# Order and size of the first loads in a gated cross-attention block: token rows ahead of the second key half, the first values in two halves around the queries

## The chip, the cores and the metric

The kernel runs on one Trainium2 chip, on all 8 of its NeuronCores, each with its own batch element. The metric is the device time of the slowest core in microseconds (us). A core has TensorE (PE; PEld is its weight load), VectorE (DVE), ScalarE (ACT), GpSimd (POOL) and SyncE (SP), which here issues nearly all loads; 16 DMA engines carry them.

## The reference, cut to what matters

```python
def _L0_xattn_ref(hidden_states, key_value_states, attention_mask, position_bias, ln_weight, w_q, w_k, w_v, w_out):
    x = _rmsnorm(hidden_states, ln_weight)
    h_q = (x @ w_q.T).reshape(b, lq, H, DH)                  # 32 heads of 128, D = 512
    h_k = (key_value_states @ w_k.T).reshape(b, lk, H, DH)
    h_v = (key_value_states @ w_v.T).reshape(b, lk, H, DH)
    score = jnp.einsum('bqhd,bkhd->bhqk', h_q, h_k) + position_bias[None]
    score = jax.nn.softmax(jnp.where(m, score, -jnp.inf), axis=-1)
    attn = jnp.einsum('bhqk,bkhd->bqhd', jnp.where(m, score, 0.0), h_v).reshape(b, lq, H * DH)
    return hidden_states + attn @ w_out.T
...
x = x + jnp.tanh(g_xattn[0]) * _L0_xattn_ref(_layernorm(x), ctx_4096, mask, ...)
x = x + jnp.tanh(g_ffn[0]) * _L0_ffn_ref(_layernorm(x), ...)   # base matmul 512x512 plus two of eight LoRA experts
```

One core computes this for 128 tokens and 128 context rows, all in float32.

## The kernel before, in words

The 32 heads are worked through in 8 groups of 4. A group needs four weight blocks of 1 MiB (keys, queries, values, output), each 128 partitions by 4 chunks of 512 columns. They go through a ring of 8 slots, the tile `raw`; SP issues the loads in the order in which its code stands, and the later ones wait until a slot is free. The loads of the whole kernel go out on one queue.

PE works in an order written out by hand. The function `stationary` makes keys or queries with the weights as the stationary operand, 4 chunks times 4 heads: 16 matmuls, which the trace shows as 32 records, two to a matmul (in the text: 32 passes). The function `values` has the context as the stationary operand and 512 columns a matmul. Some blocks are split into an upper part by ACT (`upper`) and a lower part by DVE (`lower_piece`), and three matmuls of the parts make the product (`three_passes`). Of the first group's values, chunks 0 and 1 are read from `raw` directly, as the list `UNSPLIT` says, and chunks 2 and 3 are split.

At the start PE does, in this order: 8 warm-up matmuls on zeros (`keep_clock`); the keys of group 0 (`stationary(KEY, 0)`), which wait for the first half of the key block at chunk 0 and for its second half at chunk 2; four transposes of the normalised tokens `xs`; values chunks 0 and 1; the queries of group 0; values chunk 2; the score products; values chunk 3; then group 1, and so on. `xs` comes from a short chain behind the load of the tokens `x_sb`: two statistics instructions on DVE, a few on POOL, one on DVE.

At the end, PE forms the mean of the new tokens with two small matmuls (`ps_mean`), the first when the left half of `x1` is there and the second when the right half is; each is followed by two transposes of `x1`. Behind them stand filler matmuls of the identity (`keep_clock`), then the router and LoRA product (`ps_lora`), then the base product. One filler stands between the first pair of transposes and the second mean matmul, five behind the last transposes.

The lines named in the text, of the kernel before: L222 is a load of a whole block, L228 of a bias, L234 of a half block, L239 of the tokens; L315 `upper`, L419 `lower_piece`; L581 `keep_clock`, L598 `stationary`, L604 `three_passes`, L619 the unsplit values, L636 transposes, L746 the mean, L758 the router and LoRA product.

Of the kernel before, what the change touches and what calls it, by code (L numbers as in the profile page):

```python
# [20 lines left out]
W = GH * P  # L21
# [10 lines left out]
KEY, QUERY, VALUE, OUTPUT, BASE = range(5)  # L32
BLOCKS = [(kind, 0) for kind in (KEY, QUERY, VALUE)]
# [3 lines left out]
AT = {block: n for n, block in enumerate(BLOCKS)}  # L37
# [4 lines left out]
QUARTERED = 3  # L42
# [19 lines left out]
def split_count(n, piece):  # L62

    return sum((k, i) <= (n, piece) and (k, i) not in UNSPLIT for k in SPLIT for i in range(PIECES[k]))


def flamingo_block(nc, x, ctx_t, mask, small, bias, w_k, w_q, w_v, w_o, w_base, w_lora, w_up, b_base, out):
    weights = {KEY: w_k, QUERY: w_q, VALUE: w_v, OUTPUT: w_o}
    stack = ExitStack()
    with stack:  # L70
        def sb(name, shape, dt=F32):
            return stack.enter_context(nc.sbuf_tensor(name, shape, dt))

        def sem(name):
            return stack.enter_context(nc.semaphore(name))

        ident = sb("ident", [P, P])
# [22 lines left out]
        raw = sb("raw", [P, RAW_RING, DC, W])  # L100
# [32 lines left out]
        ps_k, ps_q, ps_v, ps_s, ps_pt, ps_at, ps_o, ps_qt = [  # L133
            stack.enter_context(nc.psum_tensor(f"bank{n}", [P, W], F32)) for n in range(8)]
# [7 lines left out]

        ctx_in, x_in, small_in, mask_in = sem("ctx_in"), sem("x_in"), sem("small_in"), sem("mask_in")
        raw_in = [sem(f"raw_in{n}") for n in range(RAW_RING)]
        first_half_in = sem("first_half_in")
        bias_in = [sem(f"bias_in{n}") for n in range(2)]
        lora_in, up_in, bb_in = sem("lora_in"), sem("up_in"), sem("bb_in")

# [42 lines left out]
        def wait_loaded(engine, n):  # L191

            engine.wait_ge(raw_in[n % RAW_RING], 16 * (n // RAW_RING) + 16)
# [10 lines left out]
        block = stack.enter_context(nc.Block())  # L204

        @block.sync
        def _(sp):
            def load(n):
                kind, g = BLOCKS[n]
                before = n - RAW_RING  # L210
                if before >= 0:
                    if before == AT[VALUE, 0]:

                        sp.wait_ge(block_used, before + 1)
                    elif before in SPLIT:

                        sp.wait_ge(lower_ok, split_count(before, PIECES[before] - 1))
                    else:

                        sp.wait_ge(block_used, before + 1)  # L220
                whole = w_base if kind == BASE else weights[kind][g]
                sp.dma_start(raw[:, n % RAW_RING, :, :], whole.rearrange("p (c n) -> p c n", n=W)).then_inc(raw_in[n % RAW_RING], 16)  # L222

            def load_bias(g):
                if g >= 2:

                    sp.wait_ge(bm_ok, g - 1)
                sp.dma_start(bias_sb[:, g % 2, :, :], bias[g, :, :, :]).then_inc(bias_in[g % 2], 16)  # L228

            def load_first_keys(half, done):  # L230

                own = slice(half * DC // 2, half * DC // 2 + DC // 2)
                src = w_k[0][:, W * own.start:W * own.stop].rearrange("p (c n) -> p c n", n=W)
                sp.dma_start(raw[:, 0, own, :], src).then_inc(done, 16)  # L234

            sp.dma_start(ctx_raw[:, :, :], ctx_t).then_inc(ctx_in, 16)
            load_first_keys(0, first_half_in)
            load_first_keys(1, raw_in[0])
            sp.dma_start(x_sb[:, :], x).then_inc(x_in, 16)  # L239
            sp.dma_start(small_sb[:, :], small).then_inc(small_in, 16)  # L240
            sp.dma_start(mask8[:, :], mask).then_inc(mask_in, 16)

            for n in (AT[VALUE, 0], AT[QUERY, 0], *range(QUARTERED, len(BLOCKS))):
                load(n)
                kind, g = BLOCKS[n]
                if kind == (QUERY if g == 0 else VALUE if g == 1 else KEY):
                    load_bias(g)
                    if g == BB_WITH:
                        sp.dma_start(bb[:, :], b_base).then_inc(bb_in, 16)
            sp.dma_start(lora_w[:, :, :].rearrange("p c n -> p (c n)"), w_lora).then_inc(lora_in, 16)  # L250
            sp.dma_start(up_w[:, :], w_up).then_inc(up_in, 16)

            sp.wait_ge(y_ok, 1)
            sp.dma_start(out[:, HALVES[0]], y_sb[:, HALVES[0]]).then_inc(stored, 16)
            sp.wait_ge(stored, 16 * len(HALVES))
# [322 lines left out]
        def _(pe):  # L578
            def keep_clock(n, bank, tile):
                for _ in range(n):  # L580
                    pe.matmul(bank[:, 0:P], tile[:, :], tile[:, :], start=True, stop=True)  # L581
# [20 lines left out]
            def three_passes(dst, left, right, first, last):  # L602
                for n, (a, b) in enumerate(((0, 0), (0, 1), (1, 0))):
                    mm = pe.matmul(dst, left[a], right[b], start=first and n == 0, stop=last and n == 2, skip_group_check=True)  # L604
                return mm

            def wait_split(n, c):
                if c % (DC // PIECES[n]) == 0:
                    pe.wait_ge(lower_ok, split_count(n, c * PIECES[n] // DC))

            def right(n, c):
                return split[:, slot(n), 0, c, :], split[:, slot(n), 1, c, :]

            def values(g, own):
                n = AT[VALUE, g]
                for c in own:
                    if (n, c * PIECES[n] // DC) in UNSPLIT:
                        wait_loaded(pe, n)
                        pe.matmul(ps_v[:, :], ctx_raw[:, c, :], raw[:, n % RAW_RING, c, :], start=c == 0, stop=False,  # L619
                                  skip_group_check=True)  # L620
                        continue
                    wait_split(n, c)
                    mm = three_passes(ps_v[:, :], (ctx_hl[:, 0, c, :], ctx_hl[:, 1, c, :]), right(n, c), c == 0, c == DC - 1)
                if c == DC - 1:
                    mm.then_inc(block_used, 1)
# [8 lines left out]
            def transposes(dst, src, done, part=(0, GH)):  # L634
                for k in range(*part):
                    last = pe.transpose(dst[:, cols(k)], src[:, cols(k)], ident[:, :])  # L636
                last.then_inc(done, 1)
# [56 lines left out]
            for n in range(2):  # L694
                transposes(ps_xt[n], xs, xt_ps, PAIRS[n])
            values(0, (0, 1))
            stationary(QUERY, 0)

            pe.wait_ge(ctx_lo_ok, 1)
            values(0, (2,))  # L700
            score_products(0)
            values(0, (3,))
            for g in range(1, G):
                stationary(KEY, g)
# [38 lines left out]
            for n in range(2):  # L743

                pe.wait_ge(x1_ok, n + 1)
                mm = pe.matmul(ps_mean[:, 0:P], total[:, n:n + 1].to_broadcast([P, P]), mean_ident[:, :], start=n == 0, stop=n == 1,  # L746
                               skip_group_check=True)
                if n == 1:
                    mm.then_inc(mean_ps, 1)
                transposes(ps_x1t[n], x1, x1t_ps, PAIRS[n])  # L750
                if n == 0:
                    keep_clock(1, ps_qt, ident)
            keep_clock(5, ps_qt, ident)
            pe.wait_ge(lora_in, 16)
            for c in range(DC):
                if c % 2 == 0:
# [56 lines left out]
def build_program(shapes):  # L813

    nc = bass.Bass("TRN2", target_bir_lowering=False)
    args = {name: nc.dram_tensor(f"in_{name}", shape, dt, kind="ExternalInput").ap() for name, (shape, dt) in shapes.items()}
    args["out"] = nc.dram_tensor("out_y", (P, D), F32, kind="ExternalOutput").ap()
    flamingo_block(nc, **args)
    return nc
# [15 lines left out]
```

## Time and profile before

| | us |
|---|---|
| median of 3 runs (lowest, highest) | 145.56 (145.28, 145.74) |
| the profiled execution, its own time | 145.59 |
| its span on the slowest core, core 7 | 144.1 |
| spans of the eight cores, 0 to 7 | 143.1, 143.1, 143.2, 143.0, 144.0, 142.7, 142.7, 144.1 |

On core 7 the engines are busy for these shares of the span: PE 93%, DVE 61%, ACT 58%, POOL 10%. The span runs from the first instruction to the last of a core; the profiled execution's own time is 1.49 us longer than the longest span. In the page's forty slices PE is busy for 5, 5, 7 and 3 tenths in the first four, and for nine tenths or more from the fifth to the last but one; the granted TensorE clock is half in the fifth slice (14.4 to 18.0 us) and full in all others. So what is not full on PE lies in the first 15 us and in the last slice.

### The profile page before, as it was taken

What the parts mean: (1) busy time and instruction counts of PE and PEld (TensorE: products, weight loads), DVE (VectorE), ACT (ScalarE), POOL (GpSimd) and SP (SyncE); (2) the same over time, 40 slices, a digit from 0 to 9 for tenths busy, and PEclk for the clock granted to TensorE, in tenths of its full rate; (3) what the DMA queues carried; (4) which work ended last, traced back from release to release, by engine and by line L of the source; (5) the groups of instructions that cost most, each with busy time, mean ns of one, the idle gap of its engine ahead of it and who ended that gap; (6) DMA issues with size and microseconds to landing.
All of it is one profiled execution on the core that took longest, in us unless ns stands there. A gap on an engine that the chain in (4) does not pass through costs nothing.

```text
span 144.1 us, 2650 instructions; the slowest of 8 cores (142.7 to 144.1 us)
## 1 busy us (share of the span) xinstructions
PE 133.9 (93%) x871; PEld 118.3 (82%) x871; DVE 87.3 (61%) x130; ACT 83.5 (58%) x164; POOL 14.9 (10%) x35
## 2 busy tenths in 40 slices
PE   5573999999999999999999999999999999999992
PEld 5562398998898889888988898889888999868981
DVE  0012723338668768766776867685769416999762
ACT  0500901777297759674958396829772766894410
POOL 3005030030200030002100120003000300000200
PEclk9999599999999999999999999999999999999999
DMA  3999999999999999999999999999999980000002
GB/s 98 225 249 318 312 353 334 348 335 361 334 332 341 344 332 341 324 370 318 305 284 321 344 346 339 344 325 330 357 357 346 337 294 9 0 0 5 0 0 73
DMA packets 7357, 38.48 MB, mean 267 GB/s; under 512 B 1072, under 2 KB 1328, under 8 KB 3248
## 3 DMA queue, kind: packets, MB, share of 16 engines
q1 hardware_dynamic: 7200, 38.18, 80.0%
q8 instruction: 7, 0.11, 0.3%
q10 hardware_dynamic: 144, 0.13, 0.3%
q14 instruction: 6, 0.05, 0.1%
HBM read 38.05 MB, written 0.26 MB: 266 GB/s over the span
## 4 chain that ended last, share of the span: by engine, by line
PE 83%; DMA 7%; DVE 2%; SPq 2%; issue 2%; ACT 2%; DVEq 0%; ACTq 0%
PE bank L604 38%; PE bank L598 25%; DMA raw<-in_w_v 7%; PE bank L648 5%; PE bank L636 5%; PE bank L659 5%; PE bank L619 3%; PE bank L581 1%; ACT split L315 1%; PE bank L758 1%; DVE split L425 1%; DVE y_sb L575 1%; SPq L234 1%; PE bank L775 0%; PE bank L746 0%
## 5 line engine op out<-in xcount | busy, mean ns | idle before, releaser
L419 DVE TENSOR_TENSOR split<-raw,split 128x1024 fp32r<-128x1024 f32 (+1 forms) x42 | 48.6, 1196 | 10.8 <-ACT split L315 10.7
L315 ACT ACTIVATE split<-raw 128x1024 fp32r<-128x1024 f32 (+1 forms) x44 | 43.4, 1029 | 0.0
L598 PEld LDWEIGHTS bank<-ctx_raw,raw 128*128 128x128 f32 x256 | 29.8, 192 | 3.4 <-issue 2.8
L598 PE MATMUL bank<-ctx_raw,raw 128*128 128x128 f32 x256 | 30.2, 275 | 2.5 <-DMA raw<-in_w_k 2.5
L604 PE MATMUL bank<-split,ctx_hl 128*128 128x512 f32 x90 | 24.6, 408 | 0.0
L604 PE MATMUL bank<-split,at_hl 128*128 128x512 f32 x84 | 20.9, 393 | 0.0
L273 POOL TENSOR_TENSOR bm<-bias_sb,mneg 128x512 f32<-128x512 f32 x8 | 10.4, 1298 | 87.9 <-DVE nmax L447 75.2
L604 PEld LDWEIGHTS bank<-split,at_hl 128*128 128x128 f32 x84 | 15.6, 188 | 3.4
L333 ACT ACTIVATE p_sb<-p_sb,nmax 128x128 f32<-128x128 f32 x32 | 12.5, 391 | 10.1 <-DVE nmax L447 10.1
L604 PEld LDWEIGHTS bank<-split,ctx_hl 128*128 128x128 f32 x90 | 15.8, 189 | 2.7
L604 PE MATMUL bank<-split,x_hl 128*128 128x512 f32 x60 | 15.2, 403 | 0.0
L604 PEld LDWEIGHTS bank<-split,x_hl 128*128 128x128 f32 x60 | 10.9, 188 | 2.3
L598 PEld LDWEIGHTS bank<-xt,raw 128*128 128x128 f32 x96 | 11.2, 193 | 1.1 <-issue 1.1
L598 PE MATMUL bank<-xt,raw 128*128 128x128 f32 x96 | 11.4, 275 | 0.0
L325 ACT ACTIVATE v_sb<-bank 128x512 f32<-128x512 f32 x8 | 4.7, 593 | 9.2 <-PE bank L604 9.2
L444 DVE TENSOR_TENSOR p_sb<-bank,bm 128x512 f32<-128x512 f32 (+1 forms) x9 | 5.6, 627 | 6.2 <-PE bank L648 6.2
L659 PEld LDWEIGHTS bank<-pt_sb,v_sb 128*128 128x128 f32 x64 | 8.2, 191 | 1.2 <-issue 0.7
L648 PEld LDWEIGHTS bank<-kt_sb,qt_sb 128*128 128x128 f32 x64 | 8.2, 191 | 1.2 <-issue 0.5
L454 DVE RECIPROCAL rinv<-sums 128x4 f32<-128x4 f32 (+1 forms) x9 | 1.6, 173 | 12.5 <-ACT p_sb L333 12.5
L659 PE MATMUL bank<-pt_sb,v_sb 128*128 128x128 f32 x64 | 8.7, 277 | 0.3 <-ACT pt_sb L325 0.3
L648 PE MATMUL bank<-kt_sb,qt_sb 128*128 128x128 f32 x64 | 8.6, 277 | 0.1
L325 ACT ACTIVATE kt_sb<-bank 128x512 f32<-128x512 f32 x8 | 4.7, 594 | 4.6 <-PE bank L598 4.6
(100 smaller groups left out, 117.7 us busy)
## 6 DMA issues: line engine op xcount, KB each, us to landing
raw<-in_w_v SPq DMA_DIRECT2D x8, 1024.0 KB, 19.9
raw<-in_w_q SPq DMA_DIRECT2D x8, 1024.0 KB, 18.4
raw<-in_w_o SPq DMA_DIRECT2D x8, 1024.0 KB, 20.2
raw<-in_w_k SPq DMA_DIRECT2D x7, 1024.0 KB, 17.6
bias_sb<-in_bias SPq DMA_DIRECT2D x8, 256.0 KB, 17.6
raw<-in_w_k SPq DMA_DIRECT2D x2, 512.0 KB, 6.0
raw<-in_w_base SPq DMA_DIRECT2D x1, 1024.0 KB, 15.9
lora_w<-in_w_lora SPq DMA_DIRECT2D x1, 272.0 KB, 17.0
```

The costliest lines, as they stand in the source:

```text
L273: pool.tensor_tensor(bm[:, g % 2, :, :], bias_sb[:, g % 2, :, :], spread, ALU.add).then_inc(bm_ok, 1)
L315: act.activation(part_of(n, piece, 0), raw_of(n, piece), ACT.Copy).then_inc(base_upper_ok if n == AT[BASE, 0] else upper_ok, 1)
L325: act.activation(dst, src, ACT.Copy).then_inc(done, 1)
L333: last = act.activation(p_sb[:, cols(k)], p_sb[:, cols(k)], ACT.Exp, bias=nmax[:, k:k + 1], accum_out=sums[:, k:k + 1])
L419: ve.tensor_tensor(part_of(n, piece, 1), raw_of(n, piece), part_of(n, piece, 0).bitcast(F32), ALU.subtract).then_inc(lower_ok, 1)
L444: ve.tensor_tensor(p_sb[:, own], ps_s_of[n][:, own], bm[:, g % 2, heads, :].rearrange("p h k -> p (h k)"), ALU.add).then_inc(scored, 1)
L598: mm = pe.matmul(dst[:, cols(h)], raw[:, n % RAW_RING, c, cols(h)], tokens[:, c, :], start=c == 0 and h == 0, stop=c == DC - 1 and h == GH ...
L604: mm = pe.matmul(dst, left[a], right[b], start=first and n == 0, stop=last and n == 2, skip_group_check=True)
L619: pe.matmul(ps_v[:, :], ctx_raw[:, c, :], raw[:, n % RAW_RING, c, :], start=c == 0, stop=False, skip_group_check=True)
L636: last = pe.transpose(dst[:, cols(k)], src[:, cols(k)], ident[:, :])
L648: last = pe.matmul(ps_s_of[n][:, cols(h)], qt_sb[:, cols(h)], kt_sb[:, cols(h)], start=True, stop=True)
L659: last = pe.matmul(ps_at_of[n][:, cols(h)], v_sb[:, cols(h)], pt_sb[:, cols(h)], start=True, stop=True)
```

## The change

The loads of the first group go out in another order, and the first value block is loaded in two halves of 512 KB with a semaphore each. Tokens go ahead of the second half of the keys; the first half of the values comes next, then the whole query block, then the second half of the values, then the bias of group 0. The matmuls on the unsplit value chunks 0 and 1 wait for the first half only; the split of chunks 2 and 3 waits, as before, for the block's ring semaphore, which the second half now raises. From group 1 on the order of the loads is the same.

At the end, the filler that stood between the first transposes and the second mean matmul moves behind the last transposes. There are six fillers before and six after, so the words "one filler pair less" hold for that place alone.

```diff
-        first_half_in = sem("first_half_in")
+        first_half_in, first_values_in = sem("first_half_in"), sem("first_values_in")
...
-            def load_first_keys(half, done):
+            def load_half(block, n, half, done):
 
                 own = slice(half * DC // 2, half * DC // 2 + DC // 2)
-                src = w_k[0][:, W * own.start:W * own.stop].rearrange("p (c n) -> p c n", n=W)
-                sp.dma_start(raw[:, 0, own, :], src).then_inc(done, 16)
+                src = block[:, W * own.start:W * own.stop].rearrange("p (c n) -> p c n", n=W)
+                sp.dma_start(raw[:, n, own, :], src).then_inc(done, 16)
 
             sp.dma_start(ctx_raw[:, :, :], ctx_t).then_inc(ctx_in, 16)
-            load_first_keys(0, first_half_in)
-            load_first_keys(1, raw_in[0])
+            load_half(w_k[0], 0, 0, first_half_in)
             sp.dma_start(x_sb[:, :], x).then_inc(x_in, 16)
+            load_half(w_k[0], 0, 1, raw_in[0])
...
-            for n in (AT[VALUE, 0], AT[QUERY, 0], *range(QUARTERED, len(BLOCKS))):
+            load_half(w_v[0], AT[VALUE, 0], 0, first_values_in)
+            load(AT[QUERY, 0])
+            load_half(w_v[0], AT[VALUE, 0], 1, raw_in[AT[VALUE, 0]])
+            load_bias(0)
+            for n in range(QUARTERED, len(BLOCKS)):
                 load(n)
                 kind, g = BLOCKS[n]
-                if kind == (QUERY if g == 0 else VALUE if g == 1 else KEY):
+                if kind == (VALUE if g == 1 else KEY):
...
-                        wait_loaded(pe, n)
+                        pe.wait_ge(first_values_in, 16)
...
-                if n == 0:
-                    keep_clock(1, ps_qt, ident)
-            keep_clock(5, ps_qt, ident)
+            keep_clock(6, ps_qt, ident)
```

On SP, from the program's start, the loads stood in this order before (`raw` is the weight ring; `in_w_k`, `in_w_v` and `in_w_q` are the keys, values and queries in memory; 128x1024 is half a block):

```order
L236 DMA ctx_raw<-in_ctx_t 128x512
L234 DMA raw<-in_w_k 128x1024 x2
L239 DMA x_sb<-in_x 128x512
L240 DMA small_sb<-in_small 128x6
L241 DMA mask<-in_mask 128x128
L222 DMA raw<-in_w_v 128x2048
L222 DMA raw<-in_w_q 128x2048
L228 DMA bias_sb<-in_bias 128x512
L222 DMA raw<-in_w_k 128x2048
```

Of the changed kernel, the same place on SP:

```order
L236 DMA ctx_raw<-in_ctx_t 128x512
L234 DMA raw<-in_w_k 128x1024
L238 DMA x_sb<-in_x 128x512
L234 DMA raw<-in_w_k 128x1024
L240 DMA small_sb<-in_small 128x6
L241 DMA mask<-in_mask 128x128
L234 DMA raw<-in_w_v 128x1024
L222 DMA raw<-in_w_q 128x2048
L234 DMA raw<-in_w_v 128x1024
L228 DMA bias_sb<-in_bias 128x512
L222 DMA raw<-in_w_k 128x2048
```

The tokens have moved past half of the keys, the queries past half of the values; the last row, the keys of group 1, has the same bytes ahead of it as before.

On PE, near the program's end, before (`bank` is a PSUM bank, `total` the row sums of the new tokens, `x` the new tokens, `ident` alone the fillers):

```order
L746 MATMUL bank<-mean_ident,total 128x128
L636 MATMUL bank<-ident,x 128x128 x2
L581 MATMUL bank<-ident 128x128
L746 MATMUL bank<-mean_ident,total 128x128
L636 MATMUL bank<-ident,x 128x128 x2
L581 MATMUL bank<-ident 128x128 x5
L758 MATMUL bank<-lora_w,x1t 128x136 x4
```

Of the changed kernel, the same place on PE:

```order
L750 MATMUL bank<-mean_ident,total 128x128
L640 MATMUL bank<-ident,x 128x128 x2
L750 MATMUL bank<-mean_ident,total 128x128
L640 MATMUL bank<-ident,x 128x128 x2
L585 MATMUL bank<-ident 128x128 x6
L760 MATMUL bank<-lora_w,x1t 128x136 x4
```

One filler has left the place ahead of the second mean matmul and stands with the five others.

## Rows read from the trace of the kernel before

**Rows 1.** All cores: span and mean granted TensorE clock of a core.
```profile
core 1: 143.1 us, clock 1.000
core 2: 143.2 us, clock 0.999
...
core 4: 144.0 us, clock 0.988
core 5: 142.7 us, clock 1.000
...
core 7: 144.1 us, clock 0.988
```

**Rows 2.** Timeline, PE, core 7: start, duration, what, [idle before, releaser].
```profile
6.40 2.02 PE L598 MATMUL bank<-ctx_raw,raw 128*128 128x128 f32 x16 [1.48 <-DMA raw<-in_w_k]
9.44 2.02 PE L598 MATMUL bank<-ctx_raw,raw 128*128 128x128 f32 x16 [1.01 <-DMA raw<-in_w_k]
13.66 0.63 PE L636 MATMUL bank<-ident,xs 128*128 128x128 f32 x4 [2.21 <-DVE xs L466]
14.59 3.65 PE L619 MATMUL bank<-raw,ctx_raw 128*128 128x512 f32 x4 [0.30 <-DMA raw<-in_w_v]
18.04 3.77 PE L598 MATMUL bank<-xt,raw 128*128 128x128 f32 x32
21.57 0.94 PE L604 MATMUL bank<-split,ctx_hl 128*128 128x512 f32 x3
```

**Rows 3.** Timeline, PE, core 4: queries and the next values.
```profile
17.94 3.81 PE L598 MATMUL bank<-xt,raw 128*128 128x128 f32 x32 [1.39 <-DMA raw<-in_w_q]
21.50 0.94 PE L604 MATMUL bank<-split,ctx_hl 128*128 128x512 f32 x3
```

**Rows 4.** Timeline, PE, core 1: keys, queries, next values.
```profile
8.62 6.53 PE L598 MATMUL bank<-ctx_raw,raw 128*128 128x128 f32 x32 [3.39 <-DMA raw<-in_w_k]
...
17.14 3.73 PE L598 MATMUL bank<-xt,raw 128*128 128x128 f32 x32
20.63 0.94 PE L604 MATMUL bank<-split,ctx_hl 128*128 128x512 f32 x3
```

**Rows 5.** DMA, core 7, loads issued at 2.44, 4.89, 7.41 us; last: us to landing.
```profile
x_sb<-in_x SPq DMA_DIRECT2D x1, 256.0 KB, 7.8
...
raw<-in_w_q SPq DMA_DIRECT2D x1, 1024.0 KB, 12.7
...
raw<-in_w_k SPq DMA_DIRECT2D x1, 1024.0 KB, 13.8
```

**Rows 6.** DMA, core 4, first values, issued at 4.71 us.
```profile
raw<-in_w_v SPq DMA_DIRECT2D x1, 1024.0 KB, 8.5
```

**Rows 7.** DMA, core 1, tokens, issued at 2.44 us.
```profile
x_sb<-in_x SPq DMA_DIRECT2D x1, 256.0 KB, 8.1
```

**Rows 8.** Timeline, ACT and DVE, core 7: the split of value chunks 2 and 3.
```profile
16.82 1.14 ACT L315 ACTIVATE split<-raw 128x512 fp32r<-128x512 f32 x2
17.54 1.29 DVE L419 TENSOR_TENSOR split<-raw,split 128x512 fp32r<-128x512 f32 x2 [0.21 <-ACT split L315]
```

**Rows 9.** Windows, core 7: stretch, length, PE busy (count), granted clock, DMA share, GB/s.
```profile
16.00:18.00 2.00, 2.00 (x3) 0.50 1.01 326
```

**Rows 10.** Timeline, core 7, the last part: PE and DVE.
```profile
133.64 0.08 DVE L524 DVE_READ_ACCUMULATOR x<-bank,tg,acc 128x1 f32 x1
133.91 0.39 PE L581 MATMUL bank<-ident 128*128 128x128 f32 x2
134.14 0.39 PE L746 MATMUL bank<-mean_ident,total 128*128 128x128 f32 x2
134.58 1.28 PE L581 MATMUL bank<-ident 128*128 128x128 f32 x10
135.07 0.76 DVE L533 TENSOR_TENSOR x1t<-bank,mean_sb 128x256 f32<-128x256 f32 x2 [0.43 <-ACT mean_sb L325]
135.69 1.11 PE L758 MATMUL bank<-lora_w,x1t 128*128 128x136 f32 x8
```

## The prediction

> **What bounds the kernel now.** I read four views. The list of cores comes first, since the metric is the slowest core: cores 7 and 4 stand at 144.1 and 144.0 us, core 2 at 143.2, core 1 at 143.1, core 5 at 142.7 [rows 1]. So nothing that helps only cores 4 and 7 can be worth more than 144.1 - 143.2 = 0.9 us.
>
> The second view is PE's timeline on three cores. The reader should look at one landmark in it, the start of value chunk 2, which follows the queries of group 0. It stands at 21.57 us on core 7, 21.50 on core 4 and 20.63 on core 1 [rows 2 to 4]. Subtracted from the spans this leaves 122.53, 122.50 and 122.47 us: the rest of the program takes the same time on a late and on an early core. All of the spread between these cores is made before the landmark, and a microsecond won there is a microsecond of the span, at least down to where an early core now stands.
>
> Next, what sets the landmark on each core. On core 4 PE stands idle for 1.39 us ahead of the queries, until their weights land [rows 3]. On core 7 it is idle for 1.48 and 1.01 us ahead of the two key halves, for 2.21 us until the tokens are normalised, and for 0.30 us until the values land; then the two value matmuls (4 passes) take 3.45 us to the start of the queries, at a granted clock of 0.50, the lower of the two levels, 1.2 GHz [rows 2, 9]. On core 1 PE waits once, for the first key half, until 8.62 us, and then never again up to the landmark: the keys alone run to about 15 us, 6.5 us for 32 passes, where the same 32 passes of the queries take 3.5 (17.14 to 20.63) [rows 4]. Core 1 is bound by PE, cores 4 and 7 by loads.
>
> The third view is the landings. On core 7 tokens land at 2.44 + 7.8 = 10.24 us, queries at 4.89 + 12.7 = 17.59, the keys of group 1 at 7.41 + 13.8 = 21.21 [rows 5]. The queue was issued far ahead of this, so a load's landing is set by the bytes ahead of it. The fourth view is the end (below).
>
> **The loads, part by part.** Landings after the change follow from landings before by counting bytes in the queue, up to and with the load itself.
>
> - Second key half: context, first half, tokens, second half have the same bytes as before up to the tokens, so it lands where the tokens did: 10.24 us on core 7 (before about 9.4), 2.44 + 8.1 = 10.54 on core 1 [rows 2, 5, 7]. On core 1 it is needed after 16 of the 32 passes, at 8.62 + 3.25 = 11.9 us, so it costs nothing, with 1.3 us in hand. On core 7 the idle time ahead of it grows from 1.01 to about 1.9 us.
> - Tokens: they land halfway between the old landings of the two key halves, on core 7 about (6.3 + 9.4) / 2 = 7.8 us. From landing to the transposes it was 13.66 - 10.24 = 3.42 us, so these could start at 11.3. They then wait for the keys instead, which end at 10.3 + 2.0 = 12.3. The 2.21 us of idle time go.
> - First half of the values: halfway between tokens and old values, on core 7 (10.24 + 14.45) / 2 = 12.3 us (14.45 is the end of the wait of PE at 14.59), before the transposes end at about 12.8. The two matmuls then run from 12.8 to 16.3 at the lower level (3.45 us as before), or to 14.5 at the higher (half of that).
> - Queries: exactly half of the values have gone from ahead of them, so they land halfway between the old values and the old queries. Core 7: (14.45 + 17.59) / 2 = 16.0. Core 4: values at 4.71 + 8.5 = 13.2, queries about 17.8, so 15.5, or 16.5 if the slow part of that stretch all lies ahead of them [rows 3, 6]. The queries then start at about 16.3 on core 7. On core 4 they start when PE is free, 17.94 - 1.39 = 16.55.
> - Second half of the values: lands where the queries did, 17.6 us on core 7. The split of one chunk takes 1.14 / 2 = 0.57 us on ACT and 1.29 / 2 = 0.65 on DVE, with small steps between [rows 8]: chunk 2 is ready at about 17.7 + 0.6 + 0.1 + 0.7 = 19.1, chunk 3 0.65 us later, behind the score products. PE wants chunk 2 when the queries end, 16.3 + 3.5 = 19.8 at the earliest. Covered by 0.7 us on core 7; if that cover went, PE would wait in order, and the scores, ACT's copy of them and DVE's reductions behind it.
> - Bias of group 0 and keys of group 1: the same bytes ahead as before. SP issues one load more, so what follows is issued some 0.5 us later. Between issue and landing lie 13.8 us of queue, which hide it. Keys of group 1 land at 21.2 and are wanted at 23.4 on core 1; a core that comes 1 us earlier than now wants them at 22.4.
>
> So the landmark moves to about 16.3 + 3.5 = 19.8 on core 7 and 16.55 + 3.56 = 20.1 on core 4, and stays at 20.63 on core 1. Cores 1 and 2 are now the last, with 143.1 and at most 143.2 us. Term of the loads: 143.2 - 144.1 = -0.9 us. Its bounds: 0 if the queries of core 7 or 4 land no earlier than now; -1.4 if the cores that now end at 143.1 were also to come down to core 5's 142.7.
>
> **The filler.** PE does the same work between the first mean matmul and the LoRA product, so the latter starts at 135.69 again if PE never waits. The second mean matmul moves from 134.14 to 133.91, the place of the filler. It needs the right half's sum, which DVE has at 133.64 + 0.08 = 133.72. Elsewhere an engine started 0.15 us after its releaser's end (16.82 + 0.57 to 17.54) [rows 8], so 133.87, and the weight load ahead of the matmul wants it some 0.1 us sooner: 0 to 0.1 us of waiting. The mean is 0.15 to 0.2 us earlier for ACT and DVE, whose x1t (135.07, two of 0.38) came just before the LoRA product. But this product stands behind all six fillers, so nothing comes back [rows 10]. Bounds 0 and +0.1; I take +0.05.
>
> Sum, against the profiled execution: 145.59 - 0.9 + 0.05 = 144.74 us. The 1.49 us outside its span are taken as fixed. That execution lies 0.03 above the median of the runs, so I forecast 144.7.
>
> **Rivals.**
>
> Clock, slower. On a core whose first keys come as early as on core 7, the idle stretch ahead of the second key half grows to 1.9 us. The rows show that on core 7 the granted clock was at its lower level at 16 to 18 us, after 1.01 and 2.21 us of idle time with 2 us of work between [rows 2, 9]. If the clock now falls after the longer gap, the second 16 passes take 3.25 us (half of core 1's keys), to 13.6, transposes to 14.5, values 3.45 to 18.0, and queries at the higher level end at 21.5: core 7 is as late as now, no change. From there on, each microsecond longer at the lower level adds half of one. With half of the queries slow too, 1.5 us more: 147.0. For it: the longer gap. Against: on core 7 the queries were fast again, 3.5 us, after 3.45 us of slow work, and here continuous work would begin 6 us ahead of them. The Trainium skill, "TensorE: Matmul & The Clock Gate", section "HAM oscillation — how this bites in real kernels", says that waits for DMA between bursts of matmuls let the array fall back to the half clock, so that the next burst starts cold. The trace agrees at 14.6 us of core 7. By that rule alone the new gap would be paid for just as the old one is.
>
> No change. The queries' landing may not follow the bytes: on core 4 the values landed at 13.2 and the queries 4.6 us later, although core 7 took only 3.1 us for the same bytes. If the slow part is bound to that time of the run and not to the bytes, the queries land at 17.5 or so again. Core 4 would keep 143.9, or 145.4 with the rest; core 7's landmark would be 17.6 + 0.1 + 3.5 = 21.2, or 145.2. Together with the clock case that just reaches 21.5: about 145.4. Against: the order of landings was the order of issue throughout.
>
> Better than forecast. The cores bound by PE now end at 142.7 to 143.2, by how long their keys run slow. In an execution in which all are like core 5 the time is 142.7 + 1.49 + 0.05 = 144.2.
>
> That the change does not do what it says holds for the filler alone: six stay. Its price is in the sum.
>
> **How the numbers follow.** Forecast, 0.58: 144.7, its own range 144.4 to 145.0. Better, 0.10: 144.2. No change, 0.23: 145.4. Slower, 0.09: 147.0. What a measurement can tell from no change is 0.3%, 0.44 us: faster means below 145.12, slower above 146.0. So faster 0.68, same 0.23, slower 0.09. The range takes in the better case and most of no change, 144.1 to 145.6.
>
> **What would show it.** Right: on every core PE's idle time ahead of the transposes is gone or small; the queries start without a wait of over 0.3 us on cores like 4; the landmark's spread over the cores shrinks to 19.8 to 20.7 us, and landmark to end stays at 122.5; the slowest core is one whose keys start late and run for about 6 us with no idle time behind them. Wrong: a core with value matmuls of about 0.9 us a pass; queries landing at 17.5 or later; a wait of PE for the split of value chunk 2; a distance from landmark to end above 122.6 (group 1 then waits for loads, or the end lost time). At the end, LoRA matmuls that start later than 114.2 us after the landmark would show the filler's term.

## The result, and the profile after

The changed kernel takes 147.25 us, median of 4 runs (147.08 to 147.57), against 145.55 us (145.28 to 145.74) before. The ratio is 1.0121 with a 95% interval of 1.0097 to 1.0145: slower by 1.2%, where 144.7 us had been forecast and 144.1 to 145.6 given as the range. (The ratios in this text leave disturbed executions out.)

The list of cores after, span and mean granted TensorE clock:

```profile
core 0: 145.3 us, clock 1.000
core 1: 143.8 us, clock 1.000
core 2: 144.4 us, clock 1.000
core 3: 142.6 us, clock 0.986
core 4: 143.6 us, clock 1.000
core 5: 145.7 us, clock 1.000
core 6: 144.1 us, clock 1.000
core 7: 144.6 us, clock 0.999
```

Core 5, before one of the two earliest at 142.7 [rows 1], is now the last. PE's timeline of that core after (start, duration, what, [idle before, releaser]):

```profile
8.81 6.03 PE L602 MATMUL bank<-ctx_raw,raw 128*128 128x128 f32 x32 [3.59 <-DMA raw<-in_w_k]
14.68 0.60 PE L640 MATMUL bank<-ident,xs 128*128 128x128 f32 x4
15.11 1.88 PE L623 MATMUL bank<-raw,ctx_raw 128*128 128x512 f32 x4
16.98 3.81 PE L602 MATMUL bank<-xt,raw 128*128 128x128 f32 x32
20.55 0.95 PE L608 MATMUL bank<-split,ctx_hl 128*128 128x512 f32 x3
...
32.41 1.64 PE L608 MATMUL bank<-split,ctx_hl 128*128 128x512 f32 x6 [0.48 <-DVE split L423]
...
43.89 3.05 PE L608 MATMUL bank<-split,x_hl 128*128 128x512 f32 x12 [0.77 <-DVE split L423]
...
47.34 1.13 PE L663 MATMUL bank<-pt_sb,v_sb 128*128 128x128 f32 x8 [0.40 <-ACT pt_sb L329]
48.66 0.63 PE L640 MATMUL bank<-ident,q_sb 128*128 128x128 f32 x4 [0.20 <-ACT q_sb L329]
49.05 1.64 PE L608 MATMUL bank<-split,ctx_hl 128*128 128x512 f32 x6
```

The reader should see two things. On this core the start is as the prediction wanted it: no wait of PE between the first keys and the landmark (the start of value chunk 2), which stands at 20.55 us. But from the landmark to the end the core takes 145.7 - 20.55 = 125.15 us, where it was 122.5 on all cores compared before [rows 1 to 4]. Over the eight cores this distance was 122.4 to 122.6 us before and is 122.4 to 125.2 after. The time is lost in groups 1 and 2, which no step of the prediction expected: PE waits for split values and split queries. What those wait for stands on ACT, same core:

```profile
29.29 2.00 ACT L319 ACTIVATE split<-raw 128x1024 fp32r<-128x1024 f32 x2 [0.23 <-DMA raw<-in_w_v]
...
41.36 2.00 ACT L319 ACTIVATE split<-raw 128x1024 fp32r<-128x1024 f32 x2 [0.66 <-DMA raw<-in_w_q]
...
45.06 1.06 ACT L319 ACTIVATE split<-raw 128x1024 fp32r<-128x1024 f32 x1 [1.69 <-DMA raw<-in_w_v]
```

ACT waits for the loads of values 1, queries 2 and values 2 and hands the wait on. In the windows of this core PE is busy for less than the whole stretch in three places (columns: stretch, length, PE busy, granted clock, DMA share, GB/s):

```profile
30.00:34.00 4.00, 3.52 (x26) 1.00 1.01 304
...
42.00:46.00 4.00, 3.23 (x20) 1.00 0.99 330
46.00:50.00 4.00, 3.41 (x21) 1.00 1.01 338
50.00:60.00 10.00, 10.00 (x67) 1.00 0.99 343
```

That is 0.48 + 0.77 + 0.59 = 1.84 us of idle time as the profile books it. By starts, the whole loss is there: the same core before had its landmark and the values of group 2 here:

```profile
20.22 0.94 PE L604 MATMUL bank<-split,ctx_hl 128*128 128x512 f32 x3
...
46.07 1.65 PE L604 MATMUL bank<-split,ctx_hl 128*128 128x512 f32 x6
```

46.07 - 20.22 = 25.85 us before, 49.05 - 20.55 = 28.50 after: 2.65 us, all of 125.15 - 122.5. From there to 100 us PE is full again.

The queue shows where it began. Landings on core 5 after, for loads issued at 5.49, 6.21 and 6.90 us, last column us to landing:

```profile
raw<-in_w_v SPq DMA_DIRECT2D x1, 512.0 KB, 8.6
...
raw<-in_w_q SPq DMA_DIRECT2D x1, 1024.0 KB, 10.5
...
raw<-in_w_v SPq DMA_DIRECT2D x1, 512.0 KB, 11.5
```

The queries land at 6.21 + 10.5 = 16.7 us. They are past half of the values now, and yet come no earlier (16.4 us on this core before). The rate of the queue on core 2 shows why; the same windows before:

```profile
10.00:12.00 2.00, 2.00 (x11) 1.00 1.03 415
12.00:14.00 2.00, 2.00 (x15) 1.00 1.01 315
...
16.00:18.00 2.00, 1.62 (x9) 1.00 1.06 293
```

and after:

```profile
10.00:12.00 2.00, 2.00 (x12) 1.00 1.18 264
12.00:14.00 2.00, 2.00 (x15) 1.00 0.96 254
...
16.00:18.00 2.00, 1.62 (x9) 1.00 1.04 418
```

The DMA engines are as busy as before (share about 1), but while the first value half passes they move 264 GB/s in place of 415; when the second half passes, it is the other way round. Averaged over the eight cores, each number from that row of each core (Ka, Kb: key halves of group 0; Va, Vb: value halves of group 0, V: the whole block; K1, V1, K2: blocks of the later groups):

| GB/s at | 10-12 | 12-14 | 14-16 | 16-18 | 18-20 | 20-24 | 24-28 |
|---|---|---|---|---|---|---|---|
| before | 384 | 325 | 298 | 322 | 341 | 330 | 345 |
| after | 282 | 281 | 345 | 423 | 382 | 313 | 324 |

| landing, us | Ka | tokens | V or Va | queries | Vb | K1 | V1 | K2 |
|---|---|---|---|---|---|---|---|---|
| before | 8.2 | 10.6 | 13.5 | 16.8 | | 20.9 | 27.6 | 34.2 |
| after | 8.9 | 9.8 | 13.4 | 16.8 | 18.2 | 21.8 | 28.8 | 35.7 |

Half of the values lands when all of them had landed. The queries gain nothing, Ka loses 0.7 us, and everything behind is late by 0.9 us at first and 1.5 us by the keys of group 2.

Rate times time says more. From 10 to 14 us the changed kernel falls behind by 0.29 MB a core, but from 14 to 20 us it makes up 0.38 MB: the dip itself is repaid. What stays lost lies ahead of 10 us, 0.26 MB (105, 125 and 327 GB/s at 0 to 5, 5 to 7.5 and 7.5 to 10 us against 114, 178 and 353 before), and from 20 to 28 us, 0.15 MB. At about 340 GB/s the balance at 28 us, 0.33 MB, is 1 us of queue.

### The profile page after: what moved, and what is told of

Same layout as the page of the kernel before. It is cut to its first block, busy times and chain, and to the rows that moved or that the text cites. A ratio compares the mean times of both kernels' runs of the same rounds, so it can differ in the third digit from the quotient of the medians.

```text
span 145.7 us, 2651 instructions; the slowest of 8 cores (142.6 to 145.7 us)
## 1 busy us (share of the span) xinstructions
PE 135.1 (93%) x871; PEld 119.9 (82%) x871; DVE 89.0 (61%) x130; ACT 83.9 (58%) x164; POOL 15.4 (11%) x35
## 4 chain that ended last, share of the span: by engine, by line
PE 61%; DMA 24%; SPq 5%; ACT 3%; issue 3%; DVE 2%; POOL 1%; ACTq 0%; DVEq 0%; POOLq 0%
PE bank L608 32%; DMA raw<-in_w_v 16%; PE bank L602 15%; DMA bias_sb<-in_bias 8%; PE bank L640 4%; PE bank L652 4%; PE bank L663 3%; SPq L234 2%; SPq L241 1%; ACT split L319 1%; POOL bm L277 1%; PE bank L585 1%; SPq L222 1%; PE bank L760 1%; DVE split L429 1%
## 5 line engine op out<-in xcount | busy, mean ns | idle before, releaser
L423 DVE TENSOR_TENSOR split<-raw,split 128x1024 fp32r<-128x1024 f32 (+1 forms) x42 | 50.4, 1235 | 14.8 <-ACT split L319 14.7
L602 PEld LDWEIGHTS bank<-ctx_raw,raw 128*128 128x128 f32 x256 | 31.9, 204 | 4.4 <-issue 3.9
L602 PE MATMUL bank<-ctx_raw,raw 128*128 128x128 f32 x256 | 32.1, 287 | 3.6 <-DMA raw<-in_w_k 3.6
L608 PE MATMUL bank<-split,at_hl 128*128 128x512 f32 x84 | 20.9, 394 | 0.0
L277 POOL TENSOR_TENSOR bm<-bias_sb,mneg 128x512 f32<-128x512 f32 x8 | 10.9, 1360 | 89.3 <-DVE nmax L451 75.6
L608 PEld LDWEIGHTS bank<-split,at_hl 128*128 128x128 f32 x84 | 15.5, 188 | 3.5 <-issue 0.2
L608 PE MATMUL bank<-split,x_hl 128*128 128x512 f32 x60 | 15.3, 403 | 0.8 <-DVE split L423 0.8
```

Of the source, the lines that this page charges most:

```text
L277: pool.tensor_tensor(bm[:, g % 2, :, :], bias_sb[:, g % 2, :, :], spread, ALU.add).then_inc(bm_ok, 1)
L423: ve.tensor_tensor(part_of(n, piece, 1), raw_of(n, piece), part_of(n, piece, 0).bitcast(F32), ALU.subtract).then_inc(lower_ok, 1)
L602: mm = pe.matmul(dst[:, cols(h)], raw[:, n % RAW_RING, c, cols(h)], tokens[:, c, :], start=c == 0 and h == 0, stop=c == DC - 1 and h == GH ...
```

## The experiments

Two theories stood after this. Theory A: the value halves around the queries slow the queue. Theory B: the order is at fault, tokens (or queries) moved past other loads. Two more came with the later runs. Theory C: the cut rows are what is slow, since a half block takes 4 KB of each 8 KB row. Theory D: the order or the time is, wherever the halves lie. Every kernel was timed beside the kernel before.

**The parts one by one.** First the filler alone:

```diff
-                if n == 0:
-                    keep_clock(1, ps_qt, ident)
-            keep_clock(5, ps_qt, ident)
+            keep_clock(6, ps_qt, ident)
```

> Only the filler moves; the loads are those of before. Theory of the slower start of the queue: the end costs 0.0 to 0.1 us, so 145.5 to 145.7. Rival, the filler's place: if the 1.7 us were lost at the end, this kernel shows them, about 147.2.

Measured: ratio 1.0022 (0.9993 to 1.0050). No loss that can be told from none, so the 1.2% is not at the end.

Then the tokens alone:

```diff
-            load_first_keys(1, raw_in[0])
             sp.dma_start(x_sb[:, :], x).then_inc(x_in, 16)
+            load_first_keys(1, raw_in[0])
```

> Only the tokens move ahead of the second key half. Theory A (half blocks around the queries slow the queue): the first key half still lands later, by up to 0.7 us, as in the changed kernel (mean over the cores 8.9 us in place of 8.2), but the queue has caught up by 20 us and groups 1 and 2 do not wait: 145.3 to 146.0. Theory B (the tokens ahead cost it, since the first keys land later and everything behind them): most of the 1.7 us, 146.5 to 147.3.

Measured: 1.0033 (1.0009 to 1.0057), inside what theory A named for it. Ka lands at 8.8 us in the mean and V1 at 28.8, so it is late where the changed kernel is, but the rates at 10 to 14 us are 411 and 345 GB/s, and K2 lands at 34.8 in place of 35.7. A small loss, a quarter of the whole.

Then the values around the queries alone, tokens and fillers as before:

```diff
-            for n in (AT[VALUE, 0], AT[QUERY, 0], *range(QUARTERED, len(BLOCKS))):
+            load_half(w_v[0], AT[VALUE, 0], 0, first_values_in)
+            load(AT[QUERY, 0])
+            load_half(w_v[0], AT[VALUE, 0], 1, raw_in[AT[VALUE, 0]])
+            load_bias(0)
+            for n in range(QUARTERED, len(BLOCKS)):
```

> Only the values are loaded in halves around the queries; tokens and filler as before. Theory A: the queue moves about 280 GB/s a core at 10 to 14 us in place of 325 to 384, the values of groups 1 and 2 come late and PE waits for them: 146.5 to 147.3. Theory B: about the time of before, 145.2 to 145.8, with the queries landing 1 us earlier.

Measured: 1.0104 (1.0061 to 1.0147), nearly the whole loss. Rates at 10 to 14 us are 228 and 289 GB/s, then 429 and 413 at 16 to 20; K2 lands at 35.9 us. Theory B's time and its earlier queries (they land at 17.0) did not come. Its core 2, where PE waits in group 1:

```profile
33.80 1.63 PE L608 MATMUL bank<-split,ctx_hl 128*128 128x512 f32 x6 [1.15 <-DVE split L423]
```

Last the cut alone: the two halves one right behind the other, ahead of the queries:

```diff
             load_half(w_v[0], AT[VALUE, 0], 0, first_values_in)
+            load_half(w_v[0], AT[VALUE, 0], 1, raw_in[AT[VALUE, 0]])
             load(AT[QUERY, 0])
-            load_half(w_v[0], AT[VALUE, 0], 1, raw_in[AT[VALUE, 0]])
```

> The values are loaded in halves, one right behind the other, ahead of the queries: the order of bytes is that of before, only the cut is new. If the cut itself slows the queue: 146.3 to 147.3, as with the halves around the queries. If it is the place of the queries or of the bias among them: 145.3 to 145.8, as before.

Measured: 1.0033 (1.0000 to 1.0066). Neither of the two expectations: the cut costs a third of what it costs with the queries between. The dip is there with this order too: in the one execution that was traced, of 148.43 us against a median of 145.96, the rates are 257 and 247 GB/s at 7.5 to 12 us and 380 and 390 at 12 to 16. Here the fast stretch comes ahead of the queries. This run left both theories standing; the next one parts them.

**The cut taken away, the order kept.** The changed kernel, with the first value block laid out by the host so that each half is one piece of memory. The halves, their sizes, their order and their waits are the same:

```diff
+        w[0] = w[0].reshape(P, 2, DC * W // 2).transpose(1, 0, 2).reshape(P, DC * W)
...
+                    src = block[half * P // 2:half * P // 2 + P // 2, :].rearrange("q (t c n) -> (q t) c n", t=2, n=W)
```

> The changed kernel, but each half of the first value block lies in one piece in memory (the host lays it out so), where it was every other 4 KB of an 8 KB row. Theory C (the cut rows are what is slow: a load of every other 4 KB takes the DMA engines almost as long as whole rows): the queue moves over 320 GB/s a core at 10 to 14 us in place of 282, groups 1 and 2 do not wait or by 0.3 us at most: 145.2 to 146.2. Theory D (the order, queries between the halves, is what is slow, wherever the halves lie): 146.7 to 147.5, rates as in the changed kernel.

Measured: 0.9994 (0.9972 to 1.0016). Theory C. The windows of core 2 in this kernel:

```profile
10.00:12.00 2.00, 2.00 (x11) 1.00 1.11 424
12.00:14.00 2.00, 2.00 (x11) 1.00 0.90 317
...
16.00:18.00 2.00, 2.00 (x10) 1.00 0.98 306
```

The dip and the burst are gone; the means over the cores at 10 to 14 us are 405 and 330 GB/s. The queries now land at 15.6 us and Va at 12.6 in the mean, both earlier by about an us, as counting bytes had said (15.1 and 12.0 by the means above), and at 20 to 28 us the rates are 331 and 341 GB/s, no longer 313 and 324. So the order was not at fault, nor the size: e2 has the same loads ahead and the whole value block, and its 411 and 345 GB/s are hardly more. The Trainium skill, "DMA: Bandwidth & Descriptors", section "Measured (HBM→SBUF, 128 partitions, SWDGE, issued from GpSimd)", advises batches of at least 1 MiB for a good rate; for loads of SP behind a full queue these runs do not bear that out, 405 GB/s with halves of 512 KB against 411 with the whole block of 1 MiB.

The time, though, only came back to that of before. Two limits took the place of the old one. On core 7 the second half is split too late (PE, DVE, POOL):

```profile
16.20 3.73 PE L607 MATMUL bank<-xt,raw 128*128 128x128 f32 x32
18.93 1.27 POOL L282 TENSOR_TENSOR bm<-bias_sb,mneg 128x512 f32<-128x512 f32 x1 [4.52 <-DMA bias_sb<-in_bias]
18.97 2.38 DVE L428 TENSOR_TENSOR split<-raw,split 128x512 fp32r<-128x512 f32 x2 [1.29 <-ACT split L324]
20.89 0.93 PE L613 MATMUL bank<-split,ctx_hl 128*128 128x512 f32 x3 [0.96 <-DVE split L428]
```

PE waits 0.96 us for chunk 2. And on core 0, with the landmark at 20.35, the rest took 144.0 - 20.35 = 123.65 us: ACT waits 1.89 us for the values of group 2, and PE 0.54 us for what ACT does behind them.

**The same for the keys.** The kernel before, with only its two key halves laid out in one piece each:

```diff
-                src = w_k[0][:, W * own.start:W * own.stop].rearrange("p (c n) -> p c n", n=W)
+                src = w_k[0][half * P // 2:half * P // 2 + P // 2, :].rearrange("q (t c n) -> (q t) c n", t=2, n=W)
...
+    for name in ('w_k',):
+        shared[name] = halves_first(shared[name])
```

> The kernel before, with the two halves of the first key block each in one piece in memory. Theory C: the first key half lands earlier than 8.2 us (mean over the cores), keys and landmark come up to 1 us earlier: 144.5 to 145.2. Theory D: the start of the queue is slow by its time and not by the rows: 145.3 to 145.8.

Measured: 0.9963 (0.9930 to 0.9997), just clear of one. Ka lands at 7.2 us in the mean in place of 8.2. So the key halves of the kernel before paid for their cut rows too.

**Late landings alone.** The kernel before with one more load, which nothing uses:

```diff
+                    if g == 0:
+                        sp.dma_start(spare[0:P // 2, :], w_base[0:P // 2, :]).then_inc(spare_in, 16)
...
+            sp.wait_ge(spare_in, 16)
```

> The kernel before, with one load more that nothing uses, 512 KB, between the bias of group 0 and the keys of group 1: everything from group 1 on lands some 1.5 us later, as in the changed kernel, and nothing else is new. If late landings in groups 1 and 2 are what costs the time: PE waits in them and the time is 146.0 to 147.3. If the ring has more than 1.5 us in hand there: 145.3 to 145.8, and the loss of the changed kernel lies elsewhere.

Measured: not a clean test. The fastest of its six executions took 148.46 us, more than expected; no interval could be formed. The load went to 64 partitions, the queue fell to 235 and 189 GB/s at 16 to 20 us, and the queries ahead of it came late too, at 18.0 us in place of 16.8. What can be read from it: on core 0 PE stands idle for 2.58 us ahead of the keys of group 1, and landmark to end is 147.9 - 21.01 = 126.9 us. On core 7 the loss lies ahead of the landmark instead:

```profile
19.53 6.76 PE L602 MATMUL bank<-xt,raw 128*128 128x128 f32 x32 [3.02 <-DMA raw<-in_w_q]
```

with the clock in these windows of that core:

```profile
18.00:20.00 2.00, 0.47 (x2) 0.72 1.04 196
20.00:24.00 4.00, 4.00 (x21) 0.50 0.97 276
24.00:26.00 2.00, 2.00 (x12) 0.57 0.99 414
```

After 3.02 us of idle time the granted clock went to 0.50, the lower of the two levels (1.2 GHz), and the queries took 6.76 us in place of the 3.8 us that they take at the higher one. The Trainium skill, "TensorE: Matmul & The Clock Gate", section "HAM oscillation — how this bites in real kernels", says that a wait for DMA between bursts of matmuls makes the next burst start at half clock; these rows agree.

**Both laid out in pieces.** The changed kernel with halves of keys and values in one piece each:

```diff
-                src = block[:, W * own.start:W * own.stop].rearrange("p (c n) -> p c n", n=W)
+                src = block[half * P // 2:half * P // 2 + P // 2, :].rearrange("q (t c n) -> (q t) c n", t=2, n=W)
...
+    for name in ('w_k', 'w_v'):
+        shared[name] = halves_first(shared[name])
```

> The changed kernel, with the halves of keys and values each in one piece in memory. Theory C: the best of both, 144.4 to 145.6. Theory D: 146.7 to 147.5, as the changed kernel.

Measured: 0.9945 (0.9922 to 0.9969), faster than both kernels, as e6 was by less. Ka lands at 7.0 us, tokens 7.9, Va 12.0, queries 15.3, Vb 17.0, K1 20.9 in the mean. Landmarks stand at 18.6 to 19.9 us, 1.7 us earlier on the latest core than before. The spans fell less; a part is given back in group 1, as on core 6 (span 142.5, landmark 18.58):

```profile
18.58 0.95 PE L608 MATMUL bank<-split,ctx_hl 128*128 128x512 f32 x3
31.03 1.64 PE L608 MATMUL bank<-split,ctx_hl 128*128 128x512 f32 x6 [1.06 <-DVE split L423]
```

Landmark to end is 123.9 us there. ACT begins that split at 27.91 us, after 0.82 us of waiting for the values of group 1, which land no earlier than before (V1 at 27.7 us in the mean, 27.6 before). Five of the eight cores, with landmarks at 18.6 to 19.5 us, wait 0.56 to 1.06 us in this place.

**The last three.** The same kernel with the fillers where they stood before:

```diff
+                if n == 0:
+                    keep_clock(1, ps_qt, ident)
-            keep_clock(6, ps_qt, ident)
+            keep_clock(5, ps_qt, ident)
```

> Halves of keys and values each in one piece, the loads in the changed order, the fillers where they stood before. Theory (the filler's move costs 0.1 to 0.3 us, as the single move suggested with 1.0022): 144.4 to 145.0, 0.1 to 0.3 us less than the same kernel with the fillers moved. Rival (the move costs nothing, 1.0022 was noise): the same time within 0.1 us.

and once more with them moved:

> The same with the fillers moved, once more, beside the other two: 144.8 to 145.3, about 0.9945 of the kernel before.

Measured: 0.9951 (0.9931 to 0.9971) and 0.9951 (0.9930 to 0.9972), 144.9 and 144.8 us. The rival holds: the filler's move costs nothing that these runs can see (their intervals are 0.2%, 0.3 us, to either side).

Third, the kernel before with key halves in one piece and the tokens ahead, values whole:

```diff
-            load_first_keys(1, raw_in[0])
             sp.dma_start(x_sb[:, :], x).then_inc(x_in, 16)
+            load_first_keys(1, raw_in[0])
...
+    for name in ('w_k',):
+        shared[name] = halves_first(shared[name])
```

> The kernel before with the key halves each in one piece and the tokens ahead of the second half; values whole and ahead of the queries, fillers as before. If the split of the values around the queries is worth something once its rows are not cut: 145.0 to 145.6, slower than the two others by 0.2 to 0.6 us, since queries land behind all of the values. If only the rows of the keys matter: 144.6 to 145.1, as the others.

Measured: 0.9988 (0.9953 to 1.0023). Against 0.9951 the ratio speaks for the split of the values around the queries being worth some 0.4%, but the intervals overlap, so this is not settled.

## Why the prediction was wrong, point by point

**What bounds the kernel.** Right for the landmark and for what lay ahead of it. Wrong in one sentence: that a microsecond won ahead of the landmark is one of the span "at least down to where an early core now stands". That was read from cores whose loads were on time. It holds only as long as the landings of groups 1 and 2 stay where they were. In e8 they do (K1 20.9, V1 27.7, K2 34.1 us), and there the longest span of the traced execution falls from 144.1 to 142.9 us, about to the early core.

**The step that failed** is the rule under which all landings were worked out: that "a load's landing is set by the bytes ahead of it". The halves were taken as half of the bytes. The first half, in cut rows and ahead of the queries, landed when the whole block had: 13.4 us in the mean, where the count gave 12.0. e5 took the cut rows away, kept everything else, and the landings came within about half a microsecond of the count. The bullets that stood on it failed with it:

- Queries: forecast 16.0 us on core 7 and 15.5 to 16.5 on core 4; they land at 17.54 on core 7 (17.59 before) and at 16.11 on core 4, inside the forecast. But one core of eight says little, as the landings scatter from 16.1 to 17.5 over the cores; the mean is 16.8, as before. The largest landmark after is 21.55 us on core 7, before it was 21.57 [rows 2]. The -0.9 us were not there.
- Keys of group 1, "the same bytes ahead as before": K1 landed 0.9 us later in the mean, V1 1.2, K2 1.5. This is what lengthened the time: core 5 lost 2.65 us in groups 1 and 2.
- Tokens and keys: the tokens landed at 9.8 us in the mean, 0.8 us earlier than before. But Ka, for which the count gave no change, went from 8.2 to 8.9 us; on cores 6 and 7 it had come at 7.7 and 6.3 and now came at 8.8. In e8, with the rows in one piece, the tokens ahead did not delay it (7.0 us against 7.2 in e6).
- Second half of the values, "covered by 0.7 us": after the change the landmark comes about 0.2 us late behind the queries on five cores, and PE waits 0.96 us on core 7 of e5. The 0.65 us a chunk on DVE [rows 8] was the mis-sized term: beside POOL's masked bias two chunks take 2.38 us in place of 1.29.

**The filler**, put at +0.05 us, costs too little to be seen: e9 and e10 have the same ratio, with intervals of 0.2% to either side.

**The rivals.** "No change" named the right symptom, queries that do not land earlier, but gave it to the time of the run and not to the rows. "Clock, slower" did not come: its condition was not met, as in the traced execution after the change no core had a gap between its key halves, and the granted clock is 1.000 or nearly that on seven of eight cores. (In e8 core 4 had such a gap, 1.48 us, and its second 16 passes still took 2.02 us.) The cause that decided, cut rows in the queue, was in none of the cases. Its signs were among those named as showing the prediction wrong: queries at 17.5 us or later on core 7, and more than 122.6 us from landmark to end, which seven of the eight cores have. Late landings in groups 1 and 2 were left out because the loads there have the same bytes ahead as before. The 13.8 us between issue and landing [rows 5] were named only against the later issue, and they are no reserve against a slower queue. A reserve was worked out for the keys of group 1 alone, 1.2 to 2.2 us, and there PE did not wait. What was missing is the same for the values and queries behind them: when their loads land, and when ACT, DVE and PE want them.

**What stays open.** Why cut halves cost 0.3% next to each other (e4) and 1.0% with the queries between (e3); both contain the same bytes and rows. And why in e3 and in the changed kernel the rate is lower at 20 to 28 us (308 to 324 GB/s) when no cut row is left in the queue. As the dip at 10 to 14 us is repaid by 20 us, this later stretch is what makes the next groups late beyond the slow start that e2 and e5 have too. e5 shows that it goes when the value rows are whole; how the cut rows cause it is not shown. Open too is how much of e8's gain belongs to the changed order: e6, with the old order, has 0.9963, and the intervals overlap.

## What to carry to other kernels

Before a load is cut to get its first part sooner, look at how the part lies in memory: here a first part that took half of each row landed when the whole had (13.4 against 13.5 us). Lay such parts out in one piece, and check afterwards that the bytes a queue has moved by a later time are the same, not only the wait that the cut was for. And the 13.8 us from issue to landing were no reserve: the reserve is the distance from landing to use, block by block.

## What the runs showed of the hardware that was not expected

- Every other 4 KB of 8 KB rows, compared behind the same loads: at 10 to 12 us 228 GB/s a core (e3) against 384 with whole rows (before), and 282 (after) against 405 with the halves in one piece (e5), with the DMA engines' share near 1 in all four. The second halves then go faster: 429 (e3) and 423 (after) at 16 to 18 us against 322 (before) and 327 (e5).
- The first half of the keys lands 1.0 us earlier when it lies in one piece (7.2 us in e6 against 8.2). In all five traces with whole key rows the mean is 6.9 to 7.2 us, in all eight with cut ones 7.6 to 8.9.
- Of DVE's subtraction and POOL's addition, the one that starts later is stretched. Where they do not overlap, DVE's two pieces take 1.29 us [rows 8] and POOL's addition 1.28 (at 38.59 us of core 7 before); on core 5 after, both begin at 19.2 to 19.3. DVE's first piece takes 0.69 us, POOL's addition 1.74, and DVE's second piece 1.77:

```profile
19.23 2.38 DVE L423 TENSOR_TENSOR split<-raw,split 128x512 fp32r<-128x512 f32 x2 [0.92 <-ACT split L319]
19.32 1.74 POOL L277 TENSOR_TENSOR bm<-bias_sb,mneg 128x512 f32<-128x512 f32 x1 [4.92 <-DMA bias_sb<-in_bias]
```

  The Trainium skill, "SBUF — State Buffer", section "SBUF: two separate sides", says of the port pair that VectorE and GpSimd share that whoever has it holds it for a whole instruction, and that a VectorE operation with two SBUF inputs needs it against a GpSimd operation that reads SBUF, as both do here. These rows agree with that; no run here took one of the two away.
